# Turning the slice weights behind a token mixer, and joining scatter and attention factors into one pipeline

**Profile.** The page is one execution under the profiler, slowest core; times in us unless marked ns, Lnnn a source line. Parts: engine busy times, 40 slices in busy tenths (PEclk is TensorE's granted clock), DMA queues, the critical chain, the costliest instruction groups (busy, mean ns, idle before and its releaser), DMA issues. The chain is left out here.

```text
span 1253.2 us, 13125 instructions
## 1 busy us (share of the span) xinstructions
PE 1048.0 (84%) x4197; PEld 523.2 (42%) x4197; DVE 778.4 (62%) x1196; ACT 587.7 (47%) x1031; POOL 25.3 (2%) x38
## 2 busy tenths in 40 slices
PE   2877889995896538769999999981999999949997
PEld 1333334443555338643444344440333333325664
DVE  3533444445895532269888789967788888862332
ACT  3444332214883112255555455533677777625664
POOL 0000000000000001100000000000000020000000
PEclk9999999998998658978999899995999999979999
DMA  8999999972523008300000000001030369017885
GB/s 300 419 420 419 419 418 419 400 276 63 188 106 112 1 25 269 109 1 1 1 0 1 1 1 1 1 1 58 25 124 30 142 124 190 7 68 273 301 314 188
DMA packets 64356, 194.58 MB, mean 155 GB/s; under 512 B 6217, under 2 KB 20203, under 8 KB 55853
## 3 DMA queue, kind: packets, MB, share of 16 engines
q1 hardware_dynamic: 58268, 179.20, 37.3%
q0 software_dynamic: 6032, 14.69, 5.6%
HBM read 137.24 MB, written 14.68 MB: 121 GB/s over the span
## 5 line engine op out<-in xcount | busy, mean ns | idle before, releaser
L441 PE MATMUL gcn_acc<-gcnp_cols,gcnp_y 128*128 128x512 f32 x512 | 228.2, 603 | 45.2 <-DMA gcnp_cols<-in_adjT 25.8
L1418 PE MATMUL att_psum<-att1p_z,keep_x 128*128 128x512 f32 x512 | 234.4, 611 | 15.8 <-DVE att1p_z L1383 15.8
L1623 PE MATMUL att_acc<-att2p_z,keep_x 128*128 128x512 f32 x512 | 223.5, 599 | 27.7 <-DVE att2p_z L1601 27.7
L1372 ACT ACTIVATE att1p_z<-attn_r_rows,attn_token 128x2048 f32<-128x2048 f32 x64 | 133.9, 2095 | 125.1 <-PE att_psum L1418 124.7
L1583 ACT ACTIVATE att2p_above<-attn_r_rows,attn_token 128x1024 f32<-128x1024 f32 x128 | 158.6, 1240 | 69.3 <-DVE att2p_z L1601 64.3
L1601 DVE SCALAR_TENSOR_TENSOR att2p_z<-att2p_above,attn_token,masked_mask 128x1024 f32<-128x1024 f32 x128 | 164.6, 1287 | 37.6 <-PE att_acc L1623 37.5
L441 PEld LDWEIGHTS gcn_acc<-gcnp_cols,gcnp_y 128*128 128x128 f32 x512 | 96.7, 192 | 176.2 <-issue 172.1
L1383 DVE SCALAR_TENSOR_TENSOR att1p_z<-att1p_z,attn_token,masked_mask 128x2048 f32<-128x2048 f32 x64 | 150.3, 2349 | 21.3 <-ACT att1p_z L1372 21.1
L1623 PEld LDWEIGHTS att_acc<-att2p_z,keep_x 128*128 128x128 f32 x512 | 88.4, 191 | 162.5 <-DVE att2p_z L1601 98.9
L1418 PEld LDWEIGHTS att_psum<-att1p_z,keep_x 128*128 128x128 f32 x512 | 96.7, 194 | 139.6 <-issue 121.9
L357 ACT ACTIVATE gcnp_rows<-gcnp_rows 128x1344 f32<-128x1344 f32 (+7 forms) x56 | 75.8, 1353 | 149.2 <-DMA gcnp_rows<-in_adj 148.6
(11 more groups left out here) (324 smaller groups left out, 969.2 us busy)
## 6 DMA issues: line engine op xcount, KB each, us to landing
gcnp_cols<-in_adjT SPq DMA_DIRECT2D x64, 1024.0 KB, 10.5
mlp_picked<-masked_mask SPq DMA_DIRECT2D x64, 512.0 KB, 3.4
sw_scratch<-slig_sw SPq DMA_DIRECT2D x16, 512.0 KB, 2.7
slis_sw<-sw_scratch SPq DMA_DIRECT2D x16, 512.0 KB, 5.1
masked_mask<-in_L_ffn_WrT SPq DMA_DIRECT2D x2, 4096.0 KB, 12.1
masked_mask<-masked_mask POOLq DMA_DIRECT2D x2, 4096.0 KB, 38.3
gcnp_rows<-in_adj SPq DMA_DIRECT2D x12, 672.0 KB, 8.6
gcnp_rows<-in_adj SPq DMA_DIRECT2D x8, 928.0 KB, 9.9
```

What stands on the lines that cost most here:

```text
L441: last = nc.tensor.matmul(acc[:, c, :], y[:, t % 2, :], cols[:, 2 * (t % 2) + k // 4, (c % 4) * BANK:(c % 4 + 1) * BANK], start=t == 0, st ...
L1372: nc.scalar.activation(z[:, n % RING, :], core.r_rows[:, half * HALF:(half + 1) * HALF], ACT.Relu, scale=core.token[:, j, LOW:LOW + 1], bi ...
L1418: last = nc.tensor.matmul(core.psum[:, ACC_BANKS[half][k], :], core.x[:, j, :], z[:, n % RING, k * BANK:(k + 1) * BANK], start=j == 0, sto ...
L1623: last = nc.tensor.matmul(acc[:, 2 * c + k, :], core.x[:, j, :], z[:, c % 2, k * BANK:(k + 1) * BANK], start=j == 0, stop=j == NT - 1)
```

**Old kernel.**

| | before |
|---|---|
| median of 3 | 1255.12 us (1252.33 to 1255.56) |
| profiled execution | 1255.13 us, span 1253.2 us |
| busy PE / DVE / ACT / POOL | 1048.0 / 778.4 / 587.7 / 25.3 us |
| gather, mixer, scatter, factors | about 300 to 396, 396 to 466, 466 to 528, 528 to 561 us |
| granted TensorE clock 400:430, 430:460, 460:490, 490:520, 520:550 | 0.67, 0.50, 0.73, 1.00, 0.83 |
| PE busy in the same 30 us | 17.8, 13.9, 21.3, 28.9, 20.2 us |
| DMA share in the same 30 us | 0.01, 0.00, 0.66, 0.54, 0.06 |

**Reference program.**

```python
sw = softmax((xm @ W_slice.T + b_slice) / temp, axis=-1)        # 8 heads, 4096 tokens, 64 slices
st = einsum('bhnc,bhng->bhgc', fx, sw) / (snorm + 1e-05)         # gather: 64 slices of 512
# mixer over the 64 slices, both directions
xBC = silu(conv3(u @ in_w.T))                                    # x, B, C
dt = softplus(dt + dt_bias);  dA = exp(dt * -exp(A_log))
y = scan forward + scan backward + x * (x @ fcD_w.T + D)
yg = rmsnorm(y * silu(z)) * norm_w;  ot = yg @ out_w.T
out = einsum('bhgc,bhng->bhnc', ot, sw) @ out_w.T + out_b        # scatter back to the tokens
x = x + out
# graph attention: layernorm(x), feat_1 = x @ a[:F], feat_2 = x @ a[F:], a mask of 4096 x 4096
# routed MLP: W_in, two layers with one of 16 experts for each 64 tokens, W_out + bo
```

**Change tried.**

- Gather: the bias product behind each logits product goes. A column of the input that the normalisation makes redundant becomes a column of ones, and the weights' row 0 holds the bias.
- Mixer: forward and backward direction lie on partitions 0 to 63 and 64 to 127. The semaphores are finer, `z` comes after the convolution's input. Between its steps, and 17 tiles behind it, TensorE turns the `sw` tiles (`TURNS`), ScalarE copies them out, SP stores them to a second DRAM tensor. POOL loads `hy_outT` and the tokens in the stage.
- Scatter and factors are one stage of ten steps over eight groups of four tiles; the turned weights come straight from DRAM, and rows are copied by ScalarE.
- MLP: the output's bias product goes; POOL adds the bias to the tokens at the start of the stage.
- The setup of the slice weights at the start of the kernel has eight products fewer.

```diff
-                    nc.tensor.matmul(logits[:, b, q, :], xnT[:, b, q, :], core.wc[:, :], start=True, stop=False)
-                    ins = nc.tensor.matmul(logits[:, b, q, :], core.ones_b[:, :], core.bias3[:, 0:HG], start=False, stop=True)
+                    ins = nc.tensor.matmul(logits[:, b, q, :], xnT[:, b, q, :], core.wc[:, :], start=True, stop=True)
...
+PAIRS = NT // 2
+SW_RING = 3
+
+PAIR_ORDER = [PAIRS - 2, PAIRS - 1] + list(range(PAIRS - 2))
+
+TURNS = (2, 2, 2, 1, 2, 2, 2, 1, 1, 17)
...
+            def load(i):
+                if i >= SW_RING:
+                    sp.wait_ge(turned, 2 * (i - SW_RING) + 2)
+                sp.dma_start(slots[i % SW_RING], core.sw_dram[PAIR_ORDER[i]]).then_inc(sw_in[i % SW_RING], 16)
+
+            load(2)
+            for i in range(PAIRS):
+                if i + SW_RING < PAIRS:
+                    load(i + SW_RING)
+                sp.wait_ge(swT_ready, 2 * i + 2)
+                sp.dma_start(core.swT_dram[PAIR_ORDER[i]], swT[:, i % SW_RING, :, :].rearrange("p q n -> p (q n)")).then_inc(swT_stored[i % SW_RING], 16)
+            for k in range(SW_RING):
+                sp.wait_ge(swT_stored[k], 16 * len(range(k, PAIRS, SW_RING)))
...
+            pool.wait_ge(by_tensor, Z_DONE)
+            pool.dma_start(hy_outT, a["L0_ffn_hy_out_wT"].rearrange("(k p) n -> p k n", p=P)).then_inc(hy_in, 16)
+            pool.wait_ge(by_scalar, Z_EXPED)
+            nc.gpsimd.tensor_scalar(z_e, z_e, 1.0, None, ALU.add).then_inc(z_plus, 1)
+            pool.wait_ge(by_vector, Z_INVERTED)
+            nc.gpsimd.tensor_tensor(z, z, z_e, ALU.mult).then_inc(z_gated, 1)
+            pool.wait_ge(by_vector, Y_READY)
+            for k in range(4):
+                pool.dma_start(core.x[:, 8 * k:8 * k + 8, :], natural(core.x_dram)[:, 8 * k:8 * k + 8, :]).then_inc(core.x_back[k], 16)
...
+            nc.vector.tensor_tensor(steps, bcast_row(after[:, :], H), bcast_mid(dt[:, :], G), ALU.mult).then_inc(by_vector, 1)
+
+            dve.wait_ge(by_scalar, CONV_EXPED)
+            own(nc.vector.tensor_scalar(tap, tap, 1.0, None, ALU.add))
+            own(nc.vector.reciprocal(tap, tap))
+            own(nc.vector.tensor_tensor(xc[:, :, :], conv, tap, ALU.mult))
+            nc.vector.tensor_copy(c_pad[:, 1:G + 1], xc[G:P, 4, :]).then_inc(by_vector, 1)
+            dve.wait_ge(by_tensor, STEPS_SUMMED)
+            nc.vector.tensor_tensor(decay, ps[0][:, :].rearrange("p (h t) -> p h t", h=H), bcast_mid(w.a_pos[:, :], G),
+                                    ALU.mult).then_inc(by_vector, 1)
+            dve.wait_ge(z_plus, 1)
+            nc.vector.reciprocal(z_e, z_e).then_inc(by_vector, 1)
+
+            dve.wait_ge(by_tensor, XC_USED)
+            nc.vector.tensor_tensor(cb[:, :], ps[1][:, G:2 * G], after[:, :], ALU.mult)
+            nc.vector.tensor_tensor(heads(xdt), heads(ps[5][:, :]), bcast_mid(dt[:, :], G), ALU.mult)
+            own(nc.vector.tensor_tensor(gate[:, :], ps[1][0:G, 2 * G:2 * G + H], w.d_skip[:, :], ALU.add))
+            dve.wait_ge(by_scalar, DECAYED)
+            nc.vector.tensor_tensor(decay, decay, bcast_row(cb[:, :], H), ALU.mult).then_inc(by_vector, 1)
+            own(nc.vector.tensor_tensor(heads(y), heads(ps[5][0:G, :]), bcast_mid(gate[:, :], G), ALU.mult))
+            dve.wait_ge(by_tensor, Y_DONE)
+            own(nc.vector.tensor_tensor(y, y, ps[2][0:G, :], ALU.add))
+            dve.wait_ge(z_gated, 1)
+            nc.vector.tensor_tensor(y, y, z, ALU.mult).then_inc(by_vector, 1)
+
...
+            def keep_turned(tiles):
+                nonlocal done
+                for n in range(done, done + tiles):
+                    i = n // 2
+                    if n % 2 == 0 and i >= SW_RING:
+                        act.wait_ge(swT_stored[i % SW_RING], 16 * (i // SW_RING))
+                    act.wait_ge(turned, n + 1)
+                    nc.scalar.activation(swT[:, i % SW_RING, n % 2, :], turn_ps[:, n % 2, :], ACT.Copy).then_inc(swT_ready, 1)
+                done += tiles
...
+            keep_turned(TURNS[2])
+            act.wait_ge(by_tensor, Z_DONE)
+            nc.scalar.activation(z, ps[3][0:G, :], ACT.Copy)
+            nc.scalar.activation(z_e, ps[3][0:G, :], ACT.Exp, scale=-1.0).then_inc(by_scalar, 1)
+            keep_turned(TURNS[3])
+            act.wait_ge(by_vector, DECAY_READY)
+            nc.scalar.activation(decay, decay, ACT.Exp, scale=-1.0).then_inc(by_scalar, 1)
+            keep_turned(TURNS[4] + TURNS[5] + TURNS[6])
+            act.wait_ge(by_vector, Y_READY)
+            nc.scalar.activation(xdt[0:G, :], y, ACT.Square, accum_out=sq[0:G, 0:1]).then_inc(by_scalar, 1)
+            act.wait_ge(by_vector, VAR_READY)
+            nc.scalar.activation(sq[0:G, 1:2], sq[0:G, 0:1], ACT.Sqrt).then_inc(by_scalar, 1)
+            keep_turned(sum(TURNS[7:]))
...
+            def turn(tiles):
+                nonlocal done
+                for n in range(done, done + tiles):
+                    i = n // 2
+                    if n % 2 == 0 and i >= 2:
+                        pe.wait_ge(sw_in[i % SW_RING], 16 * (i // SW_RING + (1 if i % SW_RING == 2 else 0)))
+                    if n >= 2:
+                        pe.wait_ge(swT_ready, n - 1)
+                    for k in range(4):
+                        at = n % 2 * HG + k * P
+                        last = tr(turn_ps[:, n % 2, k * P:(k + 1) * P], slots[i % SW_RING][:, at:at + P], core.ident[:, :])
+                    last.then_inc(turned, 1)
+                done += tiles
...
+            turn(TURNS[2])
             for k in range(4):
-                mm(ps[3][0:G, :], stT[:, k, :], in_wT[:, k, 0:DI], start=k == 0, stop=k == 3)
+                last = mm(ps[3][0:G, :], stT[:, k, :], in_wT[:, k, 0:DI], start=k == 0, stop=k == 3)
+            last.then_inc(by_tensor, 1)
+            turn(TURNS[3])
+
+            pe.wait_ge(by_vector, STEPS_READY)
+            mm(ps[0][:, :], ends, steps.rearrange("p h t -> p (h t)"), start=True, stop=True).then_inc(by_tensor, 1)
+            turn(TURNS[4])
...
+            turn(TURNS[8])
+
+            pe.wait_ge(by_vector, OTT_READY)
...
+            last.then_inc(by_tensor, 1)
+            turn(TURNS[9])
...
+            def roots(g):
+                tiles = slice(4 * g, 4 * g + 4)
+                act.wait_ge(counted, g + 1)
+                nc.scalar.activation(root[:, tiles], mv[:, tiles, 1], ACT.Sqrt, bias=eps[:, 0:1]).then_inc(rooted, 1)
+
+            def copy_turned(g):
+                act.wait_ge(turned, g + 1)
+                if g >= 2:
+                    act.wait_ge(rows_done, g - 1)
+                nc.scalar.activation(xnT[:, g % 2, :], xnT_ps[:, g % 2, :], ACT.Copy).then_inc(xnT_ready, 1)
+
+            def copy_rows(g):
+                act.wait_ge(rows_done, g + 1)
+                nc.scalar.activation(core.r_rows[:, g * BANK:(g + 1) * BANK], rows_ps[:, g % 2, :], ACT.Copy).then_inc(rows_copied, 1)
+
+            for k in range(NB + 2):
+                if k < NB:
+                    roots(k)
+                if k >= 2:
+                    copy_turned(k - 2)
+                if k >= 3:
+                    copy_rows(k - 3)
+            copy_rows(NB - 1)
...
+            def add(g):
+                dve.wait_ge(scattered, g + 1)
+                if g % 2 == 0:
+                    dve.wait_ge(core.x_back[g // 2], 16)
+                nc.vector.tensor_tensor(xg[:, g, :], out_ps[:, g % 2, :, :].rearrange("p q f -> p (q f)"), xg[:, g, :], ALU.add).then_inc(added, 1)
+                dve.wait_ge(added, g + 1)
+                for t in range(4 * g, 4 * g + 4):
+                    ins = nc.vector.bn_stats(core.stats[:, t, :], core.x[:, t, :])
+                own(ins)
+                for t in range(4 * g, 4 * g + 4):
+                    ins = nc.vector.bn_aggr(mv[:, t, :], core.stats[:, t, :])
+                ins.then_inc(counted, 1)
+
+            def normalise(g):
+                tiles = slice(4 * g, 4 * g + 4)
+                dve.wait_ge(rooted, g + 1)
+                own(nc.vector.reciprocal(rstd[:, tiles], root[:, tiles]))
+                dve.wait_ge(saved[g % 2], 16 * (g // 2 + 1))
+                dve.wait_ge(counted, g + 1)
+                for t in range(4 * g, 4 * g + 4):
+                    ins = nc.vector.tensor_scalar(core.x[:, t, :], core.x[:, t, :], mv[:, t, 0:1], rstd[:, t:t + 1],
+                                                  ALU.subtract, ALU.mult)
+                ins.then_inc(normed, 1)
...
+            for k in range(NB + 1):
+                if k < NB:
+                    add(k)
+                if k >= 1:
+                    normalise(k - 1)
...
+            def scatter(g):
+                pe.wait_ge(swT_in[g % 2], 32 * (g // 2 + 1))
+                if g >= 2:
+                    pe.wait_ge(added, g - 1)
+                for q in range(4):
+                    for k in range(4):
+                        last = nc.tensor.matmul(out_ps[:, g % 2, q, :], swT[:, g % 2, q // 2, q % 2, k, :], core.way_back[:, k, :],
```

(115 more changed lines are left out.)

576 lines of the change are left out of this document (192 added, 384 removed).

**Forecast.** Stages run one after the other, so time taken from the mixer or scatter and factors shortens the whole; 6 + 2 + 3 = 11 us saved gave 1244 us, range 1225 to 1262, with 0.70 for faster.

**Outcome.** The edit cost 0.69% of the run time.

The kernel got slower: median 1261.63 us (1255.32 to 1269.22, 13 runs) against 1254.11 us (1250.31 to 1256.16, 13 runs) for the kernel before in the same comparison, a ratio of 1.0069 with the 95% interval 1.0045 to 1.0094. The profiled execution took 1259.58 us, its span 1257.8 us, against 1253.2 us before.

A forecast was written before the change was run, and what follows sets the result against it.

The forecast's parts named there:

- 6 us from the mixer: Mixer: half-width vector work and finer waits, chain and tail about 64 us against 70, 6 us saved.
- 2 from scatter and factors: Scatter and factors: the joined stage takes 94 us against 96, 2 us saved.
- fewer products at the kernel's start: Start of the kernel: fewer products, giving 3 us together with the bias products dropped in the MLP.
- no bias products in the MLP: MLP: output bias products dropped from TensorE, giving 3 us together with fewer products at the start.
- a step of 10.3 us: Scatter and factors loop: 3.6 us scatter products, 3.9 waiting, 2.2 products, 0.6 turning; six such steps are 62 us.
- its rival: Scatter loop: 3.9 us holes halve TensorE's clock, some 3 us more per step, 18 in all, 1262 us; slower given 0.18.
- The first 18 us: Scatter and factors: the first load, two filling steps and the first wait take 18 us.
- The chain: Mixer: half-width vector work and finer waits bring the chain of operations to about 44 us.
- The tail: Mixer, after the chain: 17 turned tiles follow; about 19 MB at 383 GB/s need 50 us and start slowly.
- The gather: Gather: bound by VectorE, gains nothing worth counting.

**Why the prediction was wrong.**

The forecast was 1244 us, 11 us faster, from three terms: 6 us from the mixer, 2 from scatter and factors, 3 from fewer products at the kernel's start and no bias products in the MLP. The kernel took 1261.63 us, 7.5 us more than before. The range (1225 to 1262) just held the time, the direction was wrong. By the stages of the two profiled executions the mixer gained 9.9 us, scatter and factors lost 7.9, the MLP lost 10.4, and everything until the mixer gained 1.9. So two terms failed, the third and the second.

**The main cause is the MLP's start.** The change moves the output's bias from TensorE to eight additions of 128x512 on POOL, and these run beside the small vector operations that open the stage. Seven of the eleven up to the reciprocal of the roots then take 0.7 to 1.1 us in place of 0.2, the first expert layer starts 16.5 us after the stage in place of 11.2, and TensorE, idle meanwhile, falls to half clock ahead of that layer and stays there for 17 us. The stage grew from 133.9 to 144.3 us. With the additions left out of the changed kernel it lasted 133.2 us and the kernel 1250.6; with all of them started only after the first normalisation 132.9 us and 1251.67; and four lines that add them to the kernel before, with nothing else of the change, took it to 1262.17 us, a ratio of 1.0056 (1.0030 to 1.0081), and the stage to 142.6. The failed step is "no bias products in the MLP" as a gain: it counted what TensorE sheds, and put no price on what POOL takes up and on whose way it does so. What TensorE shed was worth 0.7 us of the stage (133.9 to 133.2 with the additions gone as well), and fewer products at the start nothing that shows (the slice layer takes the roots of its statistics at 306.8 us before and at 306.6 after).

The Trainium skill, page "SBUF — State Buffer", section "SBUF: two separate sides", says that VectorE and GpSimd share a port pair under "an exclusive lock, not a bandwidth split", which whichever starts first holds for its whole instruction. The trace agrees: POOL's additions take 8.48 / 8 = 1.06 us each, and the vector operations beside them 0.97 to 1.13 us. A slowed operation ends 0.04 to 0.08 us after the addition that ran when it started. One operation with two SBUF inputs, the scalar_tensor_tensor at 1116.73, took only 0.20 us: it started 0.01 us ahead of the next addition, and that addition took 1.15 us in place of 1.08, so there POOL was the one that waited. The Trainium skill, page "GPSIMD Engine Reference", section "Key points", names the operations that collide, those with two SBUF inputs or in a two-port mode; here the reciprocal (0.33 us) and the memset (0.11 us) between them are as short as before, which agrees too. In which mode the slowed tensor-scalar operations ran, the trace does not show.

**Scatter and factors: mechanism right, sum 9 us short.** The forecast said that the joined loop only looks overlapped, since ScalarE takes the roots of the newest group before it copies the turned one. It gave a step of 10.3 us, from 6.4 of TensorE's work and 3.9 waiting, and a stage of 94 against 96. (The 3.6 us in it for a group's scatter products do not follow from 33.8 us busy, which is 4.2 for each of eight groups; at full clock they took 3.74.) The stage took 103.0 us, against 95.1 before. The failed step is, for the most part, the clock: the sum took TensorE's work at full clock throughout and left the half clock to its rival. The step of 10.6 us came close to the forecast by luck: the wait was 2.9 us and the work 7.7, at a mean clock of 0.84; the one step at full clock took 9.0. From the first waiting step on, the six steps took 64.9 us where the sum had 62. The last two groups, at half clock all along, took 11.0 (5.3 each and a short end) where it had 7, and the tail 8.7 where it had 7. The first 18 us, forecast at 18, are right. The expected wait behind the newest group is shown by the repair: with the copy first, one changed order, the stage fell to 88.6 us and the kernel to 1240.52; with the normalisation first as well to 73.7 and 1233.84. So joining the stages could give over 20 us (73.7 against 95.1 before), and what withheld it was the order of waits on two in-order engines. With the holes gone the clock stayed full from 480.6 to 518 us as well. For the whole kernel this was the larger repair: 28 us, against 10 in the MLP.

**The mixer: right, and too small.** Forecast 64 us, measured 60.9, so 10 us were saved and not 6. The chain was overestimated (44 us, measured 33) and the tail underestimated (20 us, measured 28). The tail follows the transfers, which moved 391 to 397 GB/s from 430 to 450 us with all engines taken, near the 383 GB/s that the forecast had.

**The gather gained next to nothing**, as forecast: 89.2 us before, from the roots of its statistics to the mixer, and 87.5 to 89.2 in the six executions with the change.

**The rival named the right time for half a reason.** It put 1262 us on half clock in the holes of the scatter loop, some 3 us in each of six steps. The clock did fall there, and a usual step took 1.6 us more than the one at full clock (10.6 against 9.0). The stage grew by 8 us, but the larger part, 10 us, came from the MLP, so the time was met by luck.

What stays open: the times of the changed kernel spread over 14 us (1255 to 1269), those of the kernel before over 6. The granted clock of the whole went with it, 0.936 in the run of 1255.32 and 0.916 in that of 1268.78 us. The kernel before with the additions alone fell into two groups, 1256.6 to 1259.9 us and 1264.5 to 1266.4, with the clock again lower in the slower one, so the MLP's start can spread the times by itself. No execution of the first group was profiled, so this is not shown, nor is how much the scatter loop adds.

**What to carry to other kernels.**

Elementwise work handed to POOL because it "has time" cost 10 us here, since it stood beside a chain of small vector operations, and nothing once it started behind them: look at what opens a stage. In a software pipeline (a loop that works on several groups at once, each at a different step) over in-order engines, let each engine serve the oldest group first; here one wait for the newest group ahead of an old group's copy cost TensorE 2.9 us in every step. A repair that only swaps calls on two engines and adds one wait took the kernel from 1261.6 to 1219.0 us, 2.7% below where the change started.

**What the runs showed of the hardware.**

- Vector operations of 0.2 us took 0.97 to 1.13 us beside POOL's additions of 1.08 us, until just after the running addition ended. It met tensor-tensor operations with two SBUF inputs and tensor-scalar operations, all float32, and an int32 to float32 cast (0.72 us in place of 0.18); reciprocal and memset did not slow down, and an operation that started just ahead of the addition did not either.
- In the MLP TensorE was idle for 2.36 us, busy for 1.1 and idle for 0.76 again, and by then its clock had fallen from full to half. It then stayed at half for 17 us, though in the last ten TensorE was busy 4.5 of each 5 us. Twelve products on zeros, which fill the first 5.3 us of the stage, went before this wait; in the kernel before, work followed them at once and the clock was full.
- Loads and stores between SBUF and DRAM together moved 391 to 397 GB/s for 20 us with all 16 engines taken.
